# Bias rows by broadcast transfers, one unbroken run of seven dummy products, and another stage order

**Profiler page.** One profiled execution on the slowest core, in us unless ns is written; L12 is line 12 of the kernel. 1 busy time (PEld: TensorE's weight loads), 2 busy tenths in 40 slices (PEclk: granted clock), 3 DMA queues, 4 the chain that ended last, 5 costly groups with the idle time before them and its releaser, 6 DMA issues.

```text
span 102.0 us, 2542 instructions
## 1 busy us (share of the span) xinstructions
PE 91.7 (90%) x918; PEld 78.6 (77%) x918; DVE 67.9 (67%) x196; ACT 62.3 (61%) x174; POOL 64.3 (63%) x93
## 2 busy tenths in 40 slices
PE   5999968899889998998876998999979999999990
PEld 4499967679667867876664766898759999999970
DVE  3940556977999999999968825588976786100211
ACT  5030014399867444898549599725964497969751
POOL 6700038399999967574988999889997462002220
PEclk9999999999999999999999999999999999999999
DMA  3999930001002112999970000000000000001021
GB/s 50 367 360 394 413 125 0 6 13 39 0 6 51 29 26 61 254 338 388 400 268 6 6 0 0 0 0 0 6 0 0 3 0 0 3 6 51 29 73 52
DMA packets 7022, 9.76 MB, mean 96 GB/s; under 512 B 2401, under 2 KB 3553, under 8 KB 7010
## 3 DMA queue, kind: packets, MB, share of 16 engines
q1 hardware_dynamic: 7008, 9.60, 27.1%
q10 hardware_dynamic: 2, 0.00, 0.0%
HBM read 8.68 MB, written 0.52 MB: 90 GB/s over the span
## 4 chain that ended last, share of the span: by engine, by line
PE 53%; DVE 28%; issue 8%; ACT 4%; POOL 4%; DVEq 0%; POOLq 0%; ACTq 0%
PE ring L408 7%; DVE negmax L1056 6%; PE ring L567 5%; PE score_banks L559 5%; DVE prob L993 5%; PE ring L368 4%; POOL rstd L654 4%; PE score_banks L448 3%; PE ring L388 3%; DVE cent L987 3%; DVE stats L967 2%; PE value_bank L473 2%; DVE var L980 2%; PE score_banks L503 2%; PE ring L524 2%
## 5 line engine op out<-in xcount | busy, mean ns | idle before, releaser
L654 POOL TENSOR_TENSOR rstd<-var,exponent 128x2 f32<-128x2 f32 (+2 forms) x28 | 29.8, 1069 | 15.5 <-DVE var L982 12.6
L860 ACT ACTIVATE probT<-ring 128x512 f32<-128x512 f32 x16 | 9.3, 594 | 4.8 <-PE ring L368 4.7
L368 PE MATMUL ring<-ident,prob 128*128 128x128 f32 x64 | 9.7, 280 | 2.3 <-DVE h L1092 0.8
L816 ACT ACTIVATE xnT<-ring,qkvo_col 128x256 f32<-128x256 f32 x6 | 3.4, 564 | 13.0 <-PE ring L368 13.0
L987 DVE TENSOR_SCALAR cent<-h,mv,rstd 128x128 f32<-128x128 f32 x24 | 9.1, 457 | 3.0 <-POOL rstd L654 2.8
L368 PEld LDWEIGHTS ring<-ident,prob 128*128 128x128 f32 x64 | 7.0, 141 | 4.3 <-DVE h L1092 1.0
L1056 DVE TENSOR_REDUCE negmax<-score_banks 128x16 f32<-128x1024 f32 x8 | 9.8, 1219 | 0.7 <-PE score_banks L448 0.5
L993 DVE TENSOR_TENSOR prob<-score_banks,negmax 128x1024 f32<-128x1024 f32 x8 | 9.8, 1225 | 0.3
L473 PEld LDWEIGHTS value_bank<-vdiag,probT 128*64 128x64 f32 x256 | 8.1, 138 | 2.2 <-issue 2.0
L473 PE MATMUL value_bank<-vdiag,probT 128*64 128x34 f32 x256 | 9.0, 225 | 0.3 <-DVE onorm L1070 0.3
L408 PE MATMUL ring<-first,x_sb 128*128 128x128 f32 x72 | 8.5, 275 | 0.0
(11 more groups left out here) (161 smaller groups left out, 214.3 us busy)
## 6 DMA issues: line engine op xcount, KB each, us to landing
x_sb<-xT SPq DMA_DIRECT2D x6, 384.0 KB, 7.5
fc<-fc1T SPq DMA_DIRECT2D x8, 256.0 KB, 5.2
fc<-fc2T SPq DMA_DIRECT2D x8, 256.0 KB, 5.9
first<-first_in SPq DMA_DIRECT2D x2, 384.0 KB, 3.7
first<-first_in SPq DMA_DIRECT2D x2, 192.0 KB, 4.5
kdiag<-kT SPq DMA_DIRECT2D x12, 32.0 KB, 1.9
qkvo_col<-qkvoT SPq DMA_DIRECT2D x1, 286.0 KB, 6.8
w<-w2T SPq DMA_DIRECT2D x1, 256.0 KB, 8.1
```

What stands on the lines that cost most here:

```text
L368: return nc.tensor.transpose(dst, src, ident[:])
L654: nc.gpsimd.tensor_tensor(rstd[:, k, g, at:at + n], var[:, k, g, at:at + n], exponent[:, 0:n], ALU.pow).then_inc(s_rstd[k], 1)
L860: nc.scalar.activation(probT[:, t % 2, heads], src, ACT.Exp).then_inc(S["exp_done"], 1)
```

**Timings so far.**

| | before |
|---|---|
| time, median of 3 runs | 103.97 us (103.52 to 104.17) |
| time of the profiled execution | 103.81 us |
| its span | 102.0 us |
| busy: TensorE | 91.7 us (90%) |
| busy: VectorE | 67.9 us (67%) |
| busy: ScalarE | 62.3 us (61%) |
| busy: GpSimd | 64.3 us (63%) |
| DMA | 9.76 MB, mean 96 GB/s |

**Computes.**

```python
h = patches(x) @ tok_w.T + tok_b                     # K = 768
xn = layernorm(layernorm(h)) * n1_w + n1_b
q, k, v = heads(xn @ Wq.T), heads(xn @ Wk.T), heads(xn @ Wv.T)
attn = softmax(q @ k.T / sqrt(HD))                   # 16 maps of 64 x 64 per image
lam = exp(sum(lq1 * lk1)) - exp(sum(lq2 * lk2)) + LAMBDA_INIT
a = rmsnorm((attn[0::2] - lam * attn[1::2]) @ v) @ Wo.T
hh = layernorm(a, n2_w, n2_b) + layernorm(h)
z = layernorm(gelu(layernorm(hh) @ W1.T + mb1)) @ W2.T + mb2
h = h + z + hh
n = layernorm(layernorm(h)) * ln_g + ln_b
xa = n @ attn_w.T + attn_b + layernorm(h)
y = gelu(xa @ fc1[e].T + fc1_b[e]) @ fc2[e].T + fc2_b[e]   # e = expert of the token block
out = h + gelu(y @ next_w.T + next_b)
```

**Patch.** The row products on TensorE and their copies by ScalarE are gone. `tok_b` is written to all partitions by a transfer on ScalarE's queue at the start; the other rows come by a second transfer on SyncE's queue, behind the pixels and ahead of `w2` and `w1`. The dummies are one run of seven products in place of two and four. `START` has a new order on all engines.

```diff
-WARM = (2, 4)
+WARM = (7,)
 START = {
-    "spread_rows": [0],
-    "tokens": [1, 2, 4, 11],
-    "turn_input": [3, 5, 10, 18],
-    "project_qk": [6, 7, 15, 21],
-    "scores": [9, 17, 26, 35],
+    "tokens": [0, 1, 2, 4],
+    "turn_input": [3, 5, 9, 11],
+    "project_qk": [6, 7, 12, 20],
+    "scores": [8, 16, 25, 34],
...
-    "lam_dots": [1],
-    "embedding": [3, 5, 8, 12],
-    "input_norm": [4, 7, 10, 14],
-    "softmax_shift": [11, 13, 16, 18, 21, 24, 29, 32],
+    "embedding": [2, 3, 5, 8],
+    "input_norm": [4, 7, 10, 12],
+    "lam_dots": [6],
+    "softmax_shift": [13, 14, 16, 18, 21, 24, 29, 32],
...
-    "input_affine": [2, 5, 10, 15],
-    "qk_out": [6, 7, 14, 19],
-    "fold_weights": [9],
+    "input_affine": [0, 3, 6, 8],
+    "fold_weights": [1],
+    "qk_out": [4, 5, 10, 16],
...
-    "warm_up": [-1, 0.5],
+    "warm_up": [-1],
 }
...
-            def spread_rows(n):
-
-                pe.wait_ge(s_rowin, 16)
-                pe.wait_ge(s_one, 1)
-                dst = take("spread_rows", 0)
-                mm(score_banks[:, 0:NROW - HID], one_row[:], row_in[:, HID:NROW], start=True, stop=True)
-                mm(dst[:, 0:HID], one_row[:], row_in[:, 0:HID], start=True, stop=True).then_inc(s_rowps, 1)
...
                     pe.wait_ge(S["shifted"], g * TG)
-                else:
-                    pe.wait_ge(s_row, 1)
...
+            sp.dma_start(row_sb[:, P:NROW], rows[:, P:NROW].to_broadcast([P, NROW - P])).then_inc(s_row, 16)
             sp.dma_start(w2[:], w2T).then_inc(s_w2, 16)
             sp.dma_start(w1[:], w1T).then_inc(s_w1, 16)
...
+            act.dma_start(row("tok_b"), rows[:, 0:P].to_broadcast([P, P])).then_inc(s_tokb, 16)
             act.dma_start(row_in[:], rows).then_inc(s_rowin, 16)
-
-            def rows_out(n):
-                act.wait_ge(s_rowps, 1)
-                nc.scalar.activation(row_sb[:, 0:HID], bank_of["spread_rows", 0][:, 0:HID], ACT.Copy)
-                nc.scalar.activation(row_sb[:, HID:NROW], score_banks[:, 0:NROW - HID], ACT.Copy).then_inc(s_row, 1)
...
             def lam_dots(n):
 
-                dve.wait_ge(s_row, 1)
+                dve.wait_ge(s_row, 16)
...
             def embedding(g):
                 if g == 0:
-                    dve.wait_ge(s_row, 1)
+                    dve.wait_ge(s_tokb, 16)
```

More of the change, by code:

```diff
@@ L62 @@
 START = {
-    "spread_rows": [0],
-    "tokens": [1, 2, 4, 11],
-    "turn_input": [3, 5, 10, 18],
-    "project_qk": [6, 7, 15, 21],
-    "project_v": [8, 14, 31, 34],
-    "scores": [9, 17, 26, 35],
[L69 to L83, removed]
-    "lam_dots": [1],
-    "make_mask": [2],
-    "embedding": [3, 5, 8, 12],
-    "input_norm": [4, 7, 10, 14],
-    "lam": [6],
-    "spread_k": [9],
-    "softmax_shift": [11, 13, 16, 18, 21, 24, 29, 32],
@@ new lines @@
+    "project_v": [10, 21, 27, 30],
+    "turn_scores": [13, 14, 17, 19, 22, 24, 26, 29, 31, 32, 35, 37, 39, 41, 43, 44],
+    "fold_sums": [15],
+    "attend": [18, 23, 28, 33, 38, 42, 46, 48],
+    "turn_attn": [36, 45, 50, 57],
+    "attn_out": [40, 47, 52, 59],
+    "turn_mlp": [49, 54, 60, 68],
+    "mlp_up": [51, 53, 56, 61, 62, 63, 71, 73],
+    "mlp_down": [55, 64, 67, 77],
+    "mlp_squares": [58, 66, 69, 79],
+    "turn_ffn": [65, 76, 80, 88],
+    "ffn_tokens": [70, 78, 83, 91],
+    "expert_up": [72, 74, 82, 84, 87, 90, 93, 96],
@@ new lines @@
+    "expert_down": [75, 81, 85, 89, 92, 95, 98, 99],
+    "next_layer": [86, 94, 97, 100, 101],
+    "make_mask": [0],
+    "clear_v": [1],
+    "embedding": [2, 3, 5, 8],
+    "input_norm": [4, 7, 10, 12],
+    "lam_dots": [6],
+    "spread_k": [9],
+    "lam": [11],
+    "softmax_shift": [13, 14, 16, 18, 21, 24, 29, 32],
+    "fold_rows": [15],
+    "difference": [17, 19, 22, 25, 30, 33, 38, 42],
+    "rms": [20, 23, 26, 31, 35, 39, 43, 46],
+    "rms_apply": [27, 28, 34, 36, 40, 44, 49, 50],
@@ L101 @@
+    "residual": [37, 45, 48, 55],
+    "mlp_norm": [41, 47, 52, 59],
+    "sum_squares": [51, 57, 60, 66],
+    "hidden_stats": [53, 58, 62, 67],
+    "mlp_result": [54, 61, 63, 68],
+    "ffn_norm": [56, 64, 65, 69],
     "biased": [70, 71, 72],
     "output_last": [73, 74],
-    "rows_out": [0],
-    "lam_exps": [1],
-    "input_affine": [2, 5, 10, 15],
-    "sub_scales": [3],
-    "centre_wo": [4],
-    "qk_out": [6, 7, 14, 19],
-    "values": [8, 13, 28, 29],
-    "fold_weights": [9],
-    "exponentials": [11, 12, 17, 18, 20, 21, 22, 24, 25, 26, 31, 32, 34, 37, 39, 42],
@@ L112 @@
[L112 to L123, removed]
@@ L124 @@
-    "last_gelu": [90, 95, 98, 101, 102],
-    "constants": [0],
[L126 to L138, removed]
@@ L139 @@
-    "root4": [48, 50, 58, 60],
-    "root5": [52, 55, 61, 62],
+    "input_affine": [0, 3, 6, 8],
+    "fold_weights": [1],
+    "lam_exps": [2],
+    "qk_out": [4, 5, 10, 16],
+    "values": [7, 18, 23, 28],
+    "sub_scales": [9],
+    "exponentials": [11, 12, 14, 15, 19, 20, 22, 24, 25, 27, 29, 31, 34, 36, 37, 40],
+    "centre_wo": [13],
+    "attn_square": [17, 21, 26, 32, 33, 38, 42, 46],
+    "attn_affine": [30, 39, 45, 53],
+    "second_moments": [35, 41, 48, 57],
+    "mlp_affine": [43, 52, 58, 67],
@@ new lines @@
+    "gelu_table": [44],
+    "mlp_gelu": [47, 49, 54, 59, 61, 63, 70, 72],
+    "hidden_square": [50, 51, 56, 60, 62, 64, 73, 74],
+    "mean_square": [55, 65, 68, 78],
+    "ffn_affine": [66, 75, 80, 87],
+    "ffn_tokens_out": [69, 79, 83, 89],
+    "expert_gelu": [71, 77, 81, 84, 86, 91, 93, 96],
+    "expert_out": [76, 82, 85, 90, 92, 95, 98, 99],
+    "last_gelu": [88, 94, 97, 100, 101],
+    "constants": [0],
+    "split_row": [1],
+    "root0": [2, 5, 7, 8],
+    "clear_k": [3, 4, 11],
+    "skip_input": [6, 10, 12, 19],
@@ L141 @@
+    "pair_weights": [9],
+    "scale_wo": [13],
+    "base": [14, 15, 16, 17],
+    "join": [18, 20, 22, 24, 26, 29, 32, 35],
+    "root1": [21, 23, 25, 27, 30, 33, 36, 39],
+    "root2": [28, 34, 38, 46],
+    "root3": [31, 37, 42, 51],
+    "square_pairs": [40, 41, 45, 48, 50, 52, 59, 60],
+    "sums": [43, 49, 54, 55],
+    "root4": [44, 53, 56, 61],
+    "root5": [47, 57, 58, 62],
     "output": [63, 64, 65],
-    "warm_up": [-1, 0.5],
+    "warm_up": [-1],
 }
@@ L189, in vit_layer @@
         w2_pairs = sb("w2_pairs", [P, 2, 2 * P])
-        one_row = sb("one_row", [1, P])
         mask = sb("mask", [P, RS])
@@ L290, in hidT @@
                 .rearrange("p (c n) -> p c n", n=COLS)
-        s_rowin, s_rowps, s_row, s_qkvo = sem("row_in"), sem("rows_spread"), sem("rows_ready"), sem("qkvo_in")
+        s_tokb, s_rowin, s_row, s_qkvo = sem("tok_b_in"), sem("row_in"), sem("rows_in"), sem("qkvo_in")
         XH = len(PIECES) - 1
@@ L301, in vit_layer @@
         s_ident0, s_ident, s_half = sem("ident_cleared"), sem("ident_ready"), sem("exponent_ready")
-        s_one, s_meanw = sem("one_row_ready"), sem("mean_weight_ready")
+        s_meanw = sem("mean_weight_ready")
         s_kzero, s_vzero, s_ones = sem("kdiag_cleared"), sem("vdiag_cleared"), sem("ones_ready")
@@ L334, in vit_layer @@
                      "expert_up": "fgelu_ready", "expert_down": "yT_ready", "next_layer": "biased",
-                     "fold_sums": "mlp_rows_ready", "spread_rows": "rows_ready"}
+                     "fold_sums": "mlp_rows_ready"}
         bank_of, readers_before = {}, {}
@@ L354, in deal_banks @@
                 b = min(range(len(banks)), key=lambda i: used[i])
-                readers = {"fold_sums": [s_w2rows], "spread_rows": [s_row]}\
+                readers = {"fold_sums": [s_w2rows]}\
                     .get(name) or [S[RING_USES[name]]]
@@ L586, in next_layer @@
                 ins.then_inc(S["next_done"], 1)
-            return (warm_up, spread_rows, tokens, turn_input, project_qk, project_v, scores, turn_scores, attend, turn_attn,
+            return (warm_up, tokens, turn_input, project_qk, project_v, scores, turn_scores, attend, turn_attn,
                     attn_out, turn_mlp, mlp_up, fold_sums, mlp_down, mlp_squares, turn_ffn, ffn_tokens, expert_up,
@@ L657, in constants @@
             def constants(n):
-                nc.gpsimd.memset(one_row[:], 1.0).then_inc(s_one, 1)
                 nc.gpsimd.memset(mean_w[:], 1.0 / HID).then_inc(s_meanw, 1)
@@ L695, in skip_input @@
                 if g == 0:
-                    pool.wait_ge(s_row, 1)
+                    pool.wait_ge(s_row, 16)
                 pool.wait_ge(S["xin_ready"], 3 * g + 2)
@@ L944, in last_gelu @@
                       .then_inc(S["ngelu_ready"], 1)
-            for stage, n in in_order((gelu_table, rows_out, sub_scales, centre_wo, second_moments, fold_weights, lam_exps, input_affine, qk_out, values, exponentials, attn_square, attn_affine,
+            for stage, n in in_order((gelu_table, sub_scales, centre_wo, second_moments, fold_weights, lam_exps, input_affine, qk_out, values, exponentials, attn_square, attn_affine,
                                       mlp_affine, mlp_gelu, hidden_square, mean_square, ffn_affine, ffn_tokens_out,
```

**Outcome.** The edit cost 1.4% of the run time.

The changed kernel takes 105.44 to 105.66 us, 1.0142 times the time before (95% interval 1.0079 to 1.0205): slower, where 100.8 us was forecast. These are three of its five executions: in the other two (110.71 us, and 113.47 us for the profiled one) the mean granted clock of TensorE fell to 0.92, in the profiled one by a stretch at 0.50 from about 54 to 66 us, which no execution of the kernel before showed; times and ratios here are of executions without such a fall, and traces are read up to 45 us only.

What follows compares the result with a forecast made beforehand. The prediction took TensorE's path to the first tokens, then a busy VectorE, as the bound. An earlier softmax (1.4 us) and embedding work already done made about 3.4 us, counted as 3.2: 103.97 - 3.2 = 100.8 us, range 99.5 to 102.8.

Steps and rivals of the forecast that it cites:

- The pixels were taken to land when they did before: At the start, pixels issued from 0.7 us land 3.4 to 5.1 us later, so the first pieces wait for TensorE.
- The unbroken dummies: Before the first tokens, seven dummies run without a break to about 4.8 us, giving back most of 1.4 us.
- The forecast's price for an engine that speeds up no sooner: At the first tokens, if TensorE speeds up no sooner than before the change, about 102 us remains; no separate chance.
- The first tokens were to end near 8 us: On TensorE, the last pixel piece, landing near 7 us, holds the first tokens' end at about 8: gain 2.9 us.
- softmax to start near 20.7 us: After all four token groups and the first scores, softmax starts near 20.7 us instead of 22.17, 1.4 us earlier.
- The whole change was to bring 3.2 us: Over the whole kernel, about 3.4 us gained, some lost at later waits, 3.2 us counted from 103.97 us.
- the last embedding and its normalisation: In the stretch VectorE fills, this work, about 2 us of VectorE, is already done when softmax starts.
- The named way to the other side: Rows or weights land 4 us late, in-order engines stop, time is 105 us; slower by over 1% had 0.04.

**Why the prediction was wrong.**

**The main cause: the broadcast of the token bias reads the same 512 bytes 128 times, and while it runs all transfers slump, those of the first pixels among them.** They land 5.9 to 6.7 us after issue instead of 3.4 to 5.1. With the same 64 KB read from 128 different rows, in the same place on the same queue, they land after 3.9 to 4.6 us and the kernel takes 102.5 us in place of 105.5, less than the 103.9 before the change (the token bias then holds other values, so this shows the cost and is no cure). These 3.0 us turn the gain of the rest of the change into the measured loss.

**The pixels were taken to land when they did before, so that TensorE would be what the tokens wait for.** This step failed. The landing times of 3.4 to 5.1 us after issue were read from a trace without the broadcast, and the forecast then counted the new 64 KB at the head of the pixels as nothing. It is small in bytes (0.16 us at 400 GB/s), but it took the rate down to some 150 GB/s for about 2 us; put behind the first pieces it took it down to 31 to 61 GB/s from 5.5 to 7 us. Put first on the pixels' own queue it did the same, with 105.3 us for the kernel. The Trainium skill, "DMA: Bandwidth & Descriptors", section "Issuing engines are not separate DMA queues", states that transfers run on the same 16 engines and interleave whichever engine issued them; the trace agrees, as a transfer issued by ScalarE slows those of SyncE.

**The unbroken dummies were to give back the slow start of the first tokens, 1.4 us.** The mechanism is right, its condition failed: the run of dummies was broken after all, by 2.38 us of waiting for the pixels, and all 24 records took 421 ns. With 16 dummies in place of 7 the gap was gone, the records took 275 ns, and the kernel took 104.25 us: the clock is worth 1.25 us at the end, the lateness 1.75. The forecast's price for an engine that speeds up no sooner, about 102 us, had the first of these alone. A gap need not end in the lower clock: one execution with a gap of 1.99 us kept 275 ns, another with 1.98 us went to 421. The Trainium skill, "TensorE: Matmul & The Clock Gate", section "Part 1: The HAM clock gate (the "warmup" mystery)", states that the array's clock is 1.2 or 2.4 GHz by how busy the engine has lately been; the runs agree, most plainly where, with ScalarE's table load moved to the start, the granted clock went to 0.50 at 8.5 us after a gap of 2.46 us.

**The first tokens were to end near 8 us, and softmax to start near 20.7 us.** With the different rows the first tokens end at 7.9 us, so the sum up to there holds once the pixels come. Softmax then starts at 21.80 us, 1.1 us later than the sum had it. TensorE, VectorE and GpSimd of that variant show what holds it:

```profile
20.08 1.12 PE L435 MATMUL score_banks<-kdiag,qT 32*64 32x256 f32 x32
```

```profile
12.67 0.60 DVE L970 TENSOR_SCALAR cent<-h,mv,rstd 128x128 f32<-128x128 f32 x2
...
16.86 0.42 DVE L976 TENSOR_TENSOR h<-ring,row_sb 128x256 f32<-128x256 f32 x1 [0.17 <-PE ring L397]
...
19.40 1.62 DVE L970 TENSOR_SCALAR cent<-h,mv,rstd 128x128 f32<-128x128 f32 x2
...
21.80 1.22 DVE L1039 TENSOR_REDUCE negmax<-score_banks 128x16 f32<-128x1024 f32 x1
```

```profile
19.41 1.27 POOL L725 TENSOR_TENSOR w_pairs<-w2x 128x512 f32<-128x512 f32 x1
```

The scores are there at 21.20 us; VectorE, which works without a gap from the last embedding at 16.86 us on, comes to softmax 0.6 us behind them. The new order puts that embedding ahead of softmax. A pair of normalisations that takes 0.60 us alone takes 1.62 beside GpSimd's sum of weight pairs; without that, softmax could start with the scores, so by these rows the overlap is worth at most 0.6 of the 1.1 us. No run took it away, the kernel before has such a slow pair too (1.42 us at 16.85 us), and the rest of the 1.1 us is not explained.

**The whole change was to bring 3.2 us: 1.4 from an earlier softmax, and the rest from the last embedding and its normalisation, about 2 us of VectorE, done by then.** Without the slump it brings less than half, 103.9 - 102.5 = 1.4 us on the same chip. Softmax starts 0.4 us sooner than before (21.80 against 22.17 us). Behind its start the kernel before takes 103.81 - 22.17 = 81.6 us, and two executions of variants at full clock take 80.9: with sixteen dummies 104.27 - 23.38, with one row of another tensor read 128 times 103.86 - 22.93. So the work moved ahead of softmax brings about 0.7 us behind it, not 2: that term of the sum was too large as well, and why is not shown.

**The named way to the other side was that the remaining rows or the weights land 4 us late and stop the engines.** It looked at the wrong transfer. The second broadcast, 272 KB behind the pixels, landed 9.0 us after its issue at 7.1 us, near 16.1 us, and the first reader of those rows, at 19.30 us, did not wait for it; nor did the weight fold, at 19.92 us, wait for weights. ScalarE's order, with its table load now in front of the first affine (1.28 us at 18.16 us), cost nothing either: with the load moved to the start the second affine came 2.1 us sooner and the kernel still took 105.5 us, because VectorE came no sooner to softmax for it.

**What to carry to other kernels.**

A broadcast that reads one short row for every partition is not priced by its bytes: here 64 KB held up everything in flight for about 2 us in each of the three places tried, so look at the rate in the windows around it and keep it away from transfers that an engine waits for. Work moved ahead of a stage on the engine that the stage needs delays that stage: count it on both sides. When a change puts a new transfer ahead of others, their landing times in the old trace are no longer theirs. A run of dummies is sure of its worth only if it lasts until the data is there; read the idle time in front of the first real product.

**What the runs showed of the hardware that was not expected.**

128 reads of one row of 512 bytes slow all transfers; 128 reads of different rows of the same tensor do not (pixels after 5.6 to 6.3 us against 3.9 to 4.6). The different rows also lie apart, 2,288 bytes from one to the next; rows that differ but lie side by side were not tried. While it lasts the 16 engines are busy for 0.49 to 0.64 of the time, or about 0.3 where the broadcast stood behind the first pixels. What they wait for the traces do not show. Nor is it settled why no such slump shows at the second broadcast, which is four times as large and reads a row of 2,176 bytes 128 times: the changed kernel moved 397 to 404 GB/s from 13 to 15 us, when it was in flight.

The column of the granted clock gave 1.00 in the first 12 us of the changed kernel, while the records of the tokens ran at 421 ns instead of 275: at the start of a trace the duration of like records tells more than that column.
